# A decoder layer with a state-space scan: residuals of two norms joined in PSUM, and a new order of the first transfers

### What does this kernel compute?

```python
# _L0_attn_ref (INTER 256, 16 states, a selective scan over 64 positions)
proj = x @ W_in
raw, gate = jnp.split(proj, 2, axis=-1)
h = jax.nn.silu(conv(raw, 4 taps, causal, per channel) + conv_b)
ts, Bmat, C = jnp.split(h @ W_x, [DTR, DTR + DST], axis=-1)
dt = jax.nn.softplus(ts @ W_dt + b_dt)
dA = jnp.exp(dt[..., None] * A)                  # A = -exp(A_log)
dBu = dt[..., None] * Bmat[:, :, None, :] * h[..., None]
y = _ssm(dA, dBu, C)                             # state = dA * state + dBu; y = sum over states of state * C
y = (y + h * D) * jax.nn.silu(gate)
return y @ W_out
...
x = _layernorm(x + _L0_attn_ref(x, ...))
x = _layernorm(x + _L0_xattn_ref(x, ctx_1024, ctx_1024, mask, ...))   # 16 heads of 8, keys from ctx_1024
x = _layernorm(x + tanh(x @ weight @ aux_weight1 @ aux_weight2 + bias))
```

### What was edited?

- The residual of norm 1 (x_res) and of norm 2 (x1) enters the product's PSUM bank by a product with the identity. VectorE takes the statistics from that bank, ScalarE normalises from it, and its read frees the bank. The tile r goes away; each norm has its own stats tile.
- Normalising for norm 2 moves from slot 8 to slot 7 on ScalarE, the third norm's from slot 9, before the slot's pieces, to slot 10, behind them.
- At the start the taps and w_in are loaded before x, the convolution's bias after it, and the bias is added last in the product. The first half of group 0's spreads comes in two parts (2 and 2 of 4 blocks, dt_begun and u_begun for the first), in a new order. The first convolution half of group 1 is read behind step 0 of group 0. ScalarE loads its exponential table first.

```diff
@@ sync: the order of the first loads @@
-            sp.dma_start(x_in[:, :, :], x_rows[0]).then_inc(x_loaded, 16)
...
-                for dst, src in for_conv:
-                    sp.dma_start(dst, src).then_inc(conv_in, 16)
+                for dst, src in for_taps:
+                    sp.dma_start(dst, src).then_inc(taps_in, 16)
+                sp.dma_start(x_in[:, :, :], x_rows[0]).then_inc(x_loaded, 16)
+                sp.dma_start(brow[:, 0:CH], row(t["L0_attn_conv_b"], SSP)).then_inc(bias_in, 16)
@@ sync: the spreads of group 0 @@
+                if k == -1:
+
+                    sp.wait_ge(bank_read[bank_of("dt0", k)], read("dt0", k))
+                    sp.dma_start(dt_rows[nxt, 0], dt[:, 0, :]).then_inc(dt_stored[0], 16)
+                    sp.wait_ge(bc_stored, 16)
+                    spread_states(b_rep[:, 0, :], 0, 0, b_loaded[0])
+                    sp.wait_ge(u_ready, 1)
+                    sp.dma_start(u_rows[nxt, 0], u[:, 0, :]).then_inc(u_stored[0], 16)
+                    sp.wait_ge(dt_stored[0], 16)
+                    spread_channels(dt_rep, dt_rows, 0, 0, dt_begun, slice(0, 2))
+                    sp.wait_ge(u_stored[0], 16)
+                    spread_channels(u_rep, u_rows, 0, 0, u_begun, slice(0, 2))
+                    spread_channels(dt_rep, dt_rows, 0, 0, dt_loaded[0], slice(2, N4))
+                    spread_channels(u_rep, u_rows, 0, 0, u_loaded[0], slice(2, N4))
+                    spread_states(b_rep[:, 1, :], N4, 0, b_loaded[1])
+                    load_c(0, 0)
+                    sp.wait_ge(bank_read[bank_of("dt1", k)], read("dt1", k))
+                    sp.dma_start(dt_rows[nxt, 1], dt[:, 1, :]).then_inc(dt_stored[1], 16)
+                    sp.wait_ge(u_ready, 2)
+                    sp.dma_start(u_rows[nxt, 1], u[:, 1, :]).then_inc(u_stored[1], 16)
+                elif "A" in kk:
@@ tensor @@
-                def rows_times(bank, lhsT, weights, bias):
+                def rows_times(bank, lhsT, weights, bias, residual=None):
                     mm(bank, ones_b[:, 0:P], brows[:, bias:bias + D].unsqueeze(1).to_broadcast([SSP, NP, D]),
                        start=True, stop=False, skip_group_check=True)
+                    if residual is not None:
+                        rows_of(bank, residual)
...
+                def rows_of(bank, src, first=False):
+
+                    mm(bank, ident[:, :], src.rearrange("p i d -> p (i d)"), start=first, stop=False,
+                       skip_group_check=True)
...
                     if kind == "outp":
                         bank = job(name)
+                        pe.wait_ge(xres_loaded, k * 16)
+                        rows_of(bank, x_res[:, :, :], True)
                         wait_read("y1")
...
                     if kind == "x1tr":
                         bank = job(name)
-                        pe.wait_ge(x1_ready, k)
+
+                        wait_read("outp")
...
-                        rows_times(bank, attT, wT[:, 3, :], CH)
+                        rows_times(bank, attT, wT[:, 3, :], CH, x1[:, par, :, :])
...
-                        pe.wait_ge(x2_ready, k - 1)
+
+                        wait_read("wo")
@@ scalar @@
+            nc.scalar.preload_act_table_set("exp_and_others")
...
-                    if n % HALF == 0:
+                    if k == 0 and n == 0:
+                        act.wait_ge(dt_begun, N4 * 16)
+                    elif n % HALF == 0 or k == 0 and n == 1:
                         act.wait_ge(dt_loaded[half], (k + 1) * N4 * 16)
...
-                    wait(act, r3_ready, k - 2)
+
+                    wait(act, o_ready, k - 2)
                     act.wait_ge(work_ready, ready("ffn", k))
...
-                        normalise(0, k - 1, r[:, 0, :, :], x1[:, nxt, :, :], x1_ready)
+                        normalise(0, k - 1, rows(work("outp")), x1[:, nxt, :, :], bank_read[bank_of("outp", k)])
...
-                    if m == 8:
-                        normalise(1, k - 2, r[:, 1, :, :], x2, x2_ready)
+                    if m == 7:
+                        normalise(1, k - 2, rows(work("wo")), x2, bank_read[bank_of("wo", k)])
...
-                    if "V" in kk and m == 9:
-                        third_norm(k - 3)
+                    if k == 0 and m == 0:
+
+                        tanh_conv0(-1)
...
+                    if "V" in kk and m == 10:
+                        third_norm(k - 3)
@@ vector @@
                 def first_norm():
-                    src = work("outp")
-                    dve.wait_ge(xres_loaded, k * 16)
-                    V.tensor_tensor(r[:, 0, :, :], rows(src), x_res[:, :, :],
-                                    ALU.add).then_inc(bank_read[bank_of("outp", k)], 1)
-                    dve.wait_ge(bank_read[bank_of("outp", k)], read("outp", k))
-                    statistics(0, r[:, 0, :, :])
+                    statistics(0, rows(work("outp")))

                 def second_norm():
-                    src = work("wo")
-                    V.tensor_tensor(r[:, 1, :, :], rows(src), x1[:, par, :, :],
-                                    ALU.add).then_inc(bank_read[bank_of("wo", k)], 1)
-                    dve.wait_ge(bank_read[bank_of("wo", k)], read("wo", k))
-                    statistics(1, r[:, 1, :, :])
+                    statistics(1, rows(work("wo")))
...
@@ gpsimd: the first scan input @@
-                    if n % HALF == 0:
+                    if group == 0 and n == 0:
+                        pool.wait_ge(u_begun, N4 * 16)
+                    elif n % HALF == 0 or group == 0 and n == 1:
                         pool.wait_ge(u_loaded[half], (group + 1) * N4 * 16)
```

More of the change, by code:

```diff
@@ L202, in decoder_layer @@
         x_res = sb("x_res", [P, NP, D])
-        r = sb("r", [P, 2, NP, D])
-        stats = sb("stats", [P, NP, 6])
+        stats = sb("stats", [P, 3, NP, 6])
         mv = sb("mv", [P, 3, NP, 2])
@@ L231, in decoder_layer @@
         u_rows = nc.dram_tensor("u_rows", [2, NH2, P, R], F32, kind="Internal").ap()
-        conv_in, ssp_in, consts_in = sem("conv_in"), sem("ssp_in"), sem("consts_in")
+        taps_in, bias_in, ssp_in, consts_in = sem("taps_in"), sem("bias_in"), sem("ssp_in"), sem("consts_in")
         x_loaded, ctx_loaded, xres_loaded = sem("x_loaded"), sem("ctx_loaded"), sem("xres_loaded")
@@ L241, in decoder_layer @@
         u_loaded = [sem(f"u_half{i}_loaded") for i in range(NH2)]
+        dt_begun, u_begun = sem("dt_begun"), sem("u_begun")
         stored = sem("stored")
@@ L257, in decoder_layer @@
         pr_ready = sem("pr_ready")
-        x1_ready, x2_ready, o_ready = sem("x1_ready"), sem("x2_ready"), sem("o_ready")
+        o_ready = sem("o_ready")
         dve_step = sem("dve_step")
@@ L289, in _ @@
             row = lambda a, p: a.rearrange("(o n) -> o n", o=1).to_broadcast([p, a.shape[0]])
-            for_conv = [(brow[:, 0:CH], row(t["L0_attn_conv_b"], SSP)),
-                        (w_in[:, :], t["L0_attn_W_in"]),
-                        (w_conv[:, :, :], t["L0_attn_conv_w"].rearrange("k o c -> o k c").to_broadcast([P, KC, CH]))]
+            for_taps = [(w_conv[:, :, :], t["L0_attn_conv_w"].rearrange("k o c -> o k c").to_broadcast([P, KC, CH])),
+                        (w_in[:, :], t["L0_attn_W_in"])]
             for_ssp = [(w_x[:, :, :], t["L0_attn_W_x"].rearrange("(c p) n -> p c n", p=P)),
@@ L309, in _ @@
                       (maski[S:2 * S, :], t["mask_1x1xSxS2_ik0"][0, 0])]
-            assert (len(for_conv), len(for_ssp), len(loads)) == (N_CONV, N_SSP, N_CONSTS)
-            sp.dma_start(x_in[:, :, :], x_rows[0]).then_inc(x_loaded, 16)
+            assert (len(for_taps), len(for_ssp), len(loads)) == (N_TAPS, N_SSP, N_CONSTS)
             with nc.allow_non_contiguous_dma(reason="channels of small vectors go to the partitions"):
-                for dst, src in for_conv:
-                    sp.dma_start(dst, src).then_inc(conv_in, 16)
+                for dst, src in for_taps:
+                    sp.dma_start(dst, src).then_inc(taps_in, 16)
+                sp.dma_start(x_in[:, :, :], x_rows[0]).then_inc(x_loaded, 16)
+                sp.dma_start(brow[:, 0:CH], row(t["L0_attn_conv_b"], SSP)).then_inc(bias_in, 16)
                 for dst, src in for_ssp:
@@ L326, in spread_states, with spread_channels @@
                                  ).then_inc(loaded, 16)
-            def spread_channels(dst, rows, group, half, loaded):
-                src = rows[group % 2, half].rearrange("(j c) r -> c j r", c=C32)
+            def spread_channels(dst, rows, group, half, loaded, blocks=slice(0, N4)):
+                src = rows[group % 2, half].rearrange("(j c) r -> c j r", c=C32)[:, blocks, :]
                 for i in range(N4):
-                    sp.dma_start(dst[i * C32:(i + 1) * C32, half * N4:(half + 1) * N4, :], src).then_inc(loaded[half], 16)
+                    sp.dma_start(dst[i * C32:(i + 1) * C32, half * N4 + blocks.start:half * N4 + blocks.stop, :],
```

(61 more changed lines are left out.)

### What does the profiler show before the change?

The page is one execution under the profiler, slowest core; times in us unless marked ns, Lnnn a source line. Parts: engine busy times, 40 slices in busy tenths (PEclk is TensorE's granted clock), DMA queues, the critical chain, the costliest instruction groups (busy, mean ns, idle before and its releaser), DMA issues. The chain is left out here.

```text
span 1181.0 us, 18595 instructions
## 1 busy us (share of the span) xinstructions
PE 907.8 (77%) x6348; PEld 441.6 (37%) x6348; DVE 1051.7 (89%) x1498; ACT 737.4 (62%) x1211; POOL 1022.6 (87%) x584
## 2 busy tenths in 40 slices
PE   5567788887878788788879878787887879776783
PEld 2212233443444243344434343443344434333352
DVE  3588899999999999899998999999998999999962
ACT  2454756657575775757576575757667575756653
POOL 2599898989989999999989899998999899899712
PEclk9768889898989899898989989888998989889897
DMA  3934564644445464543547465344746535364000
GB/s 93 240 80 118 119 148 105 147 106 117 116 102 140 85 178 101 142 109 89 134 86 188 92 150 118 91 117 83 190 91 153 125 90 117 82 167 87 10 19 18
DMA packets 121807, 134.15 MB, mean 114 GB/s; under 512 B 33425, under 2 KB 67698, under 8 KB 121714
## 3 DMA queue, kind: packets, MB, share of 16 engines
q1 hardware_dynamic: 121714, 132.97, 48.1%
HBM read 106.70 MB, written 22.02 MB: 109 GB/s over the span
## 5 line engine op out<-in xcount | busy, mean ns | idle before, releaser
L1014 DVE TENSOR_TENSOR_SCAN st<-ps,dbu 128x512 f32<-128x512 f32 x512 | 594.2, 1205 | 33.7 <-issue 20.7
L1219 POOL TENSOR_TENSOR dbu<-u_rep,b_rep 128x1024 f32<-128x1024 f32 x256 | 600.1, 2364 | 12.7 <-DMA u_rep<-u_rows 12.3
L704 ACT ACTIVATE ps<-dt_rep,a_rep 128x504 f32<-128x504 f32 x512 | 344.5, 683 | 221.1 <-DVE st L1014 218.4
L1229 POOL TENSOR_TENSOR st<-st,c_rep 128x1024 f32<-128x1024 f32 x128 | 302.0, 2359 | 65.9 <-DVE st L1014 65.9
L515 PE MATMUL ps<-st,ysel 128*32 128x512 f32 x1024 | 160.8, 706 | 118.4 <-DVE st L1021 94.8
L1021 DVE TENSOR_TENSOR st<-st,ps 128x1024 f32<-128x1024 f32 x128 | 155.6, 1215 | 2.5 <-PE ps L634 0.5
L537 PE MATMUL ps<-xTp,w_conv 128*128 128x512 f32 x256 | 125.9, 617 | 0.0
L485 PE MATMUL ps<-ident,pr 128*128 128x128 f32 x512 | 81.7, 312 | 52.0 <-ACT pr L724 50.4
L724 ACT ACTIVATE pr<-pr 128x1024 f32<-128x1024 f32 x64 | 67.5, 1055 | 71.3 <-DVE pr L990 70.9
L485 PEld LDWEIGHTS ps<-ident,pr 128*128 128x128 f32 x512 | 66.1, 161 | 99.2 <-issue 98.4
L515 PEld LDWEIGHTS ps<-st,ysel 128*32 128x32 f32 x1024 | 21.3, 112 | 172.7 <-DVE st L1021 107.5
(11 more groups left out here) (122 smaller groups left out, 1133.7 us busy)
## 6 DMA issues: line engine op xcount, KB each, us to landing
dt_rep<-dt_rows SPq DMA_DIRECT2D x128, 256.0 KB, 4.8
u_rep<-u_rows SPq DMA_DIRECT2D x128, 256.0 KB, 7.2
b_rep<-bc_rows SPq DMA_DIRECT2D x256, 64.0 KB, 4.3
dt_rows<-dt SPq DMA_DIRECT2D x32, 256.0 KB, 2.7
u_rows<-u SPq DMA_DIRECT2D x32, 256.0 KB, 5.0
c_rep<-bc_rows SPq DMA_DIRECT2D x128, 64.0 KB, 3.8
x_in<-in_x_dram SPq DMA_DIRECT2D x16, 256.0 KB, 3.0
ctx_in<-in_ctx_dram SPq DMA_DIRECT2D x16, 256.0 KB, 5.9
```

The source lines that it names most:

```text
L704: A(batches(da[:, c, :])[:, :, 1:], batches(dt_rep[:, first + c, :])[:, :, 1:], ACT.Exp, scale=a_rep[:, first + c, q:q + 1]).then_inc(exp_ ...
L1014: V.tensor_tensor_scan(st[:, states(k, n), c * R:(c + 1) * R], da[:, c, :], dbu[:, (k * STEPS + n) % NDB, c * R:(c + 1) * R], 0.0, ALU.mul ...
L1219: Q.tensor_tensor(dbu[:, (group * STEPS + n) % NDB, :].rearrange("p (c r) -> p c r", c=2), u_rep[:, first:first + 2, :], b_rep[:, q, :].un ...
L1229: Q.tensor_tensor(both, both, c_rep[:, place, :].unsqueeze(1).to_broadcast([P, 2, R]), ALU.mult).then_inc(cs_pool, 1)
```

### How long did it take before?

| quantity | value |
|---|---|
| time, median of 3 runs | 1182.09 us (1176.77 to 1182.87) |
| time of the profiled execution | 1182.75 us |
| its span in the profile | 1181.0 us |
| VectorE (DVE) busy | 1051.7 us, 89% |
| GpSimd (POOL) busy | 1022.6 us, 87% |
| TensorE (PE) busy | 907.8 us, 77% |
| ScalarE (ACT) busy | 737.4 us, 62% |
| scans on VectorE (L1014) | 512 of 1205 ns, 594.2 us |
| scan inputs on GpSimd (L1219) | 256 of 2364 ns, 600.1 us |
| 128 x 512 f32 products of the convolution (L537) | 256 of 617 ns |

### Faster or slower?

Change in run time: -3.6%.

| | median | lowest to highest | ratio to before (95% interval) |
|---|---|---|---|
| before | 1182.48 us | 1176.77 to 1183.18 | 1 |
| changed | 1137.99 us | 1136.27 to 1141.11 | 0.9637 (0.9598 to 0.9675) |

The changed kernel is 44 us faster. The forecast was 1167 us, with a range from 1154 to 1179.

A forecast was written before the change was run, and what follows sets the result against it. VectorE was taken to set the pace (60.81 of 65 us), then GpSimd, some 5 us slack. Net 0.5 to 0.9 us per group, 8 to 14 in all, plus 3 to 5 at the start: 1182 less about 15, 1167 us, range 1154 to 1179.

The forecast's parts named there:

- Two of these in 16 groups are 1.44 x 16 = 23 us of VectorE, the ceiling of this part: VectorE's two residual additions per group: each takes 0.68 us, delays statistics by 0.72 us; removing them gains at most 23 us.
- The moved third normalisation I count as nothing: Third norm's normalising on ScalarE, moved from slot 9 to slot 10: counted as no gain.
- The identity product and VectorE's wait of 0.5 us: Added 512-column product, 0.5 to 0.6 us: hidden before scan outputs; in the second norm VectorE waits about 0.5 us.
- The bank that stays taken: Second norm's PSUM bank, held until ScalarE normalises: 1.64 us moves before step 8's exponentials, loss 0 to 0.5 us.
- The forecast way to slower: TensorE, stalled behind the taken bank, delays values, scores and step sizes: 2 us lost against 1.4 won per group, about 1190 us.
- The start, 3 to 5 us: GpSimd's 12.3 us wait for spread inputs: half-size first transfers and an earlier first convolution bring it 3 to 5 us forward.

### Why was the prediction wrong?

**The main cause.** The change took off VectorE not only 1.4 us of work a group but as much waiting again (20.6 us over 14 groups), which the forecast had at nothing. The kernel before was held up by two engines that came late at the same place of each group, steps 8 to 13 of its 16 scan steps. ScalarE made the exponential of step 10 behind the third norm's normalisation of 1.64 us, which could wait, so the scan waited 1.58 us. And TensorE, with idle stretches of 1.5 to 2.7 us before, was granted 1.2 GHz in steps 4 and 8 to 9, and in step 12 of every other group (mean clock there 0.58 to 0.62 of full speed). So transposes took 1.94 us in place of 1.06 us, and VectorE waited for what hung on them. The change takes most of both away: the period of a group fell from 68.3 to 65.4 us. Of VectorE's waits the 1.58 us ahead of scan 10 went, and 0.31 us and 0.48 us behind slow TensorE products; 0.96 us came up ahead of scan 8. Either part by itself leaves TensorE late:

- With the third normalisation moved alone, the kernel took 1180.78 us (1182.48 before): the scan's wait fell by 1.14 us a group, and 0.98 us came up as waits for slow TensorE products (0.34 us in step 10, and 1.24 us in place of 0.60 us in step 13).
- With residuals and start as changed and the normalisation at its old place, it took 1167.99 us, 30 us more than the changed kernel. The scan waited 1.58 us again, and TensorE, kept waiting 1.92 us by the late ScalarE, was granted 1.2 GHz in step 10 of seven of ten groups, where VectorE then waited 1.3 to 1.5 us for its product, and in step 12 of the others.
- With the residual additions back on VectorE and the rest as changed, it took 1174.28 us. With only products added to that kernel that nothing reads, 6 a group in TensorE's idle stretches, it took 1139.69 us, beside 1137.99 us for the changed kernel. So a clock that stays up is enough to bring back nearly all that the joined residuals brought, although VectorE then still makes the additions. The filling products only add to TensorE's work; what they better in the trace is its clock (0.54 to 0.93 around step 8) and the waits behind it.

**"Two of these in 16 groups are 1.44 x 16 = 23 us of VectorE, the ceiling of this part".** This is the step that failed: the forecast took VectorE's time for the two residual additions as the most that joining them could gain. The work taken off is as forecast: VectorE works 19.0 us less over 14 steady groups, 1.36 us a group, and the statistics cost as much from PSUM (0.88 us) as from SBUF. But it was no ceiling, since it counted VectorE's work and not its waits, of which another 20.6 us went in the same groups. The prediction read the engine's busy share, 60.81 of 65 us, as its limit and left about 4 us of idle time unread (a group in fact lasts 68.3 us, 3.6 us of them idle). TensorE's clock, which stood in the same row with 0.89, entered no term.

**"The moved third normalisation I count as nothing".** This step failed too: the move is worth 30 us in the changed kernel, and nothing measurable by itself. The row that would have told it was the exponential of step 10 behind the normalisation, with 1.58 us of idle time ahead of the scan. The profile put that wait down to "issue", and the prediction didn't ask what it was.

**The identity product and VectorE's wait of 0.5 us.** The product that adds the residual in PSUM was put at 0.5 to 0.6 us and takes 1.02 us, because the count of the page's group is of instructions, two to an f32 product of 512 columns. The wait did not come all the same: the second norm's statistics begin without one in the steady groups.

**The bank that stays taken.** The forecast was that the sum's PSUM bank, taken until ScalarE has normalised from it, holds back the second step-size product and with it the exponentials of step 8, for 0 to 0.5 us a group. The mechanism is right. TensorE waits 3.02 us for ScalarE's read, and scan 8 now waits 0.96 us a group, twice the 0.5 us that was the upper bound. A part of it is TensorE's clock again: where the step-size product ran at full clock (1.12 us) scan 8 waited 0.69 us, and where the clock fell under it (1.75 us) it waited 1.04 us. The forecast way to slower, 2 us a group lost, was this mechanism at a size that it did not reach.

**The start, 3 to 5 us.** Under-sized by the traces: the second group's first scan comes 6.9 us earlier. The new start took 6.5 us off a kernel without the joined residuals (1180.78 to 1174.28 us). Putting the old start back into the changed kernel cost 3.8 us, a difference within the scatter of its executions.

**What the additions themselves are worth** can't be read from one run. Made as well in the changed kernel, with their result unread, they cost 24.1 us (1162.06 us), or 1.7 us a group, of which 1.36 us are their own time; in that run the clock fell from 0.938 to 0.917 and VectorE waited for TensorE ahead of them. The kernel with the 6 filling products makes them too and is only 1.7 us slower than the changed one, within the scatter; the changed one in turn pays the 0.96 us a group ahead of scan 8. Their price thus depends on what TensorE does beside them.

**What stays open.** Why the joined residuals keep TensorE at full clock in steps 8 to 12 was not isolated. They add about 2 us of products a group and shift the engine's long wait to the step-size product of step 6, and either may do it. From the kernel before to the changed one, TensorE's idle stretch ahead of the state sums of step 4 fell from 2.7 to 1.5 us and that ahead of the transposes of step 8 from 2.2 to 1.6 us in the median, while two stretches of 0.9 and 2.0 us in step 7 became one of 3.3 us. There the clock now falls in most groups (mean 0.77 over 7.5 us), under products of which only scan 8 feels the delay. The length of the stretch alone doesn't decide: ahead of step 12 it was 1.50 us in both kernels, and in one group of the changed kernel 3.17 us ahead of step 8 were followed by products at full speed. Nor was a fill tried with the normalisation at its old place.

The Trainium skill, "TensorE: Matmul & The Clock Gate", section "HAM oscillation — how this bites in real kernels", tells of a kernel whose TensorE falls back to half clock in the DMA waits between its bursts, so that each burst starts slow. This case's trace agrees for the kernel with the additions back on VectorE, where the waits are for other engines: over the 7 us around idle stretches of 1.97 and 2.32 us the granted clock was 0.54, and filling them brought it to 0.93.

### What carries over to other kernels?

Where two engines come late at the same place, undoing one of the delays can show nothing, and a part that measures nothing alone can be worth 30 us beside another; before a wait is priced, look at what stands right behind it. Look in the timeline for the same TensorE instructions at two speeds (1.94 and 1.06 us here), and read the granted clock by stretch where another engine waits for them: an engine that is busy 77% of the time can still set the pace by its clock. A few products that nothing reads in its idle stretches are a cheap test of it, if each is sized from the trace: 14 of them a group gave 6 us, and 6 gave 35 us.

### What did the runs show of the hardware that was not expected?

- Four kernels, with and without the additions on VectorE and with either order on ScalarE, had the same period of 68.3 us a group, and with the idle stretches filled by 6 products it went to 65.6 us at once. VectorE's idle time in them went from 3.4 to 4.9 us a group, so what one change took off came back as waiting. That a slower group leaves TensorE idle longer, and a low clock makes the group slower, so that the two hold each other, would explain a long period, though not why all four have the same period; this was only argued.
- Reading PSUM in place of SBUF cost nothing here: VectorE's statistics took 0.88 us from a PSUM bank and 0.87 us from SBUF, and ScalarE's four normalisations 1.50 us from PSUM and 1.64 us from SBUF.
